# Tile 1's residual of the time mixing added by TensorE in PSUM, and another order of the later stages

### What does this kernel compute?

```python
og = groupnorm(scan(r, k, v, w)) * gn_w + gn_b
x1 = x + og * g @ Wo.T                 # time mixing with its residual
xc = _ln(x1, ln2_w, ln2_b)             # layer norm
xk2, xr2 = xc + sx2 * ffn_maa_k, xc + sx2 * ffn_maa_r
return x1 + sigmoid(xr2 @ Wfr.T) * (square(relu(xk2 @ Wfk.T)) @ Wfv.T)
```

### Which lines change?

For tile 1, TensorE first puts the residual `xB` into the bank by identity products and adds the product with Wo to it. VectorE takes the statistics of the layer norm from the bank, ScalarE copies the sum back to `xB`, and VectorE normalises `xB`. Tile 0 stays as it was. The two sets of dummy products ahead of tile 1's `cturn` (2) and `scan` 6 (7) go, and 6 come ahead of its `oturn` 0. The orders of TensorE, VectorE, ScalarE and GpSimd change in their second half.

```diff
 WARM = {
-    ("cturn", 0, 1): 2, ("mix2", 2, 0): 5, ("scan", 4, 0): 2, ("scan", 6, 1): 7, ("sum", 1, 0): 1,
+    ("mix2", 2, 0): 5, ("oturn", 0, 1): 6, ("scan", 4, 0): 2, ("sum", 1, 0): 1,
 }
...
                 elif name == "outg":
-                    pe.wait_ge(og_ok, t + 1)
-                    dense_N(kn(b5[t]), lambda k, c: tB[t][:, k, tok(c)], lambda k: w("wo", k)).then_inc(og_ps, 1)
+                    if t == 0:
+                        pe.wait_ge(og_ok, 1)
+                        dense_N(kn(b5[t]), lambda k, c: tB[t][:, k, tok(c)], lambda k: w("wo", k)).then_inc(og_ps, 1)
+                    else:
+                        pe.wait_ge(gt_sb, 2 * t + 1)
+                        for c in range(TT):
+                            into(kn(b5[t])[:, c, :], ident, xB[t][:, c, :], c == 0, False)
+                        pe.wait_ge(og_ok, 2)
+                        for c in range(TT):
+                            for k in range(2):
+                                last = into(kn(b5[t])[:, c, :], tB[t][:, k, tok(c)], w("wo", k), False, c + k == 2)
+                        last.then_inc(og_ps, 1)
...
+                elif name == "norm2" and t:
+                    act.wait_ge(bn_a["B"][t], TT)
+                    A(flat(xB[t][:, :, :]), b5[t][:, :], ACT.Copy).then_inc(x1_ok, 1)
...
                 elif name == "norm2":
                     dve.wait_ge(og_ps, t + 1)
-                    V.tensor_tensor(xB[t][:, :, :], kn(b5[t]), xB[t][:, :, :], ALU.add).then_inc(x1_ok, 1)
-                    dve.wait_ge(x1_ok, t + 1)
-                    layer_stats("B", t, xB[t])
+                    if t == 0:
+                        V.tensor_tensor(xB[t][:, :, :], kn(b5[t]), xB[t][:, :, :], ALU.add).then_inc(x1_ok, 1)
+                        dve.wait_ge(x1_ok, t + 1)
+                    layer_stats("B", t, kn(b5[t]) if t else xB[t])
                     dve.wait_ge(rs_b["B"][t], 1)
+                    if t:
+                        dve.wait_ge(x1_ok, TILES)
                     layer_norm("B", t, b3[t], xB[t]).then_inc(hc_ok, 1)
```

More of the change, by code:

```diff
@@ L113 @@
     "PE": (
-        "AAAAWaAaAAAAAaAaAAAAAaAAaBaBAaBBaBaaBBBBaWBBBBBBBBBaaBBBBBBBaBBBBaaBBBBBaWBBBBbBbKBbbKbbaKbbbbCbbbbb"
-        "CbbbCCbbbbbbCCbkbCbbbCbbbCbbbbkkbMbCbCcMCcccCbcCcCccCcmcmccCcccCccc"
+        "AAAAWaAaAAAAAaAaAAAAAaAAaBaBAaBBaBaaBBBBaWBBBBBBBBBaaBBBBBBBaBBBBaaBBBBBaWBBBBbBbKBbbKbbKbbbCbbabbbb"
+        "CbCbCbbbbbbbbCkCbbCbbCbMMbbbCbbbkCbbkbbCcCcccCcCcCccCcmcmccCCcccccc"
     ),
     "DVE": (
-        "AAAAAAAWaAAAAWaaAAaAAAaAaAABaaBBBaBaBaBBBaBBaBKBBKBaaBBBBBBBBBBBBBBBBBBaBaBBBaaWBBbBbbbkbbbbbCbCbMbb"
-        "bbbCbbbbCbbCbbCbbbbbbbCbCbbbCbCbmkbKbMkbccCCcCcCcccCcCcCcccccmCcccc"
+        "AAAAAAAWaAAAAWaaAAaAAAaAaAABaaBBBaBaBaBBBaBBaBKBBKBaaBBBBBBBBBBBBBBBBBBaBaBBBaaWBBbBbbbMmMbkbbbCbbbC"
+        "mbCbbbbbbbbCbbCbbCkbbbbbbbCCbbCKbbbbbbCbkcCcCccCcCccCcCccccccCCcccc"
     ),
     "ACT": (
-        "AAAAAaAAAAAaAaWAAaAaAAAAWaBaAaaBBaaBBBBBBBBBBBBBaBBBBBBBaBBBBaBBBaBBBaBBBBaBbaabbbBBbbKKbMKbbbCMbbbb"
-        "bbbbbCbbbbCbbbCbmCWCbbCbbCbkCbbbbbkkbCCcCccbcCcCccCbcCcmcccCCcccccc"
+        "AAAAAaAAAAAaAaWAAaAaAAAAWaBaAaaBBaaBBBBBBBBBBBBBaBBBBBBBaBBBBaBBBaBBBaBBBBaBbaabbbBBbbKKKbbbMCMbbbbb"
+        "bbbbbbbbbbWCCbbCbCmbkCbbbCbbCmbCbbkCbbkbbCcCcccCcCccCCCCccccccccccc"
     ),
@@ L126 @@
         "AAaAAAAAAAAaAAAAAAAaWWAaaaaCaaABaKBBKaBaBacKaBBBBBCCcCBaBBBBBBBBBBBBcBcBBBWkBBkBkBBBCBBcBBBaBaaabBbb"
-        "bbbbbCbbbbbbbbbMMbCbcbbbbmbbbbbbbmbbcbbbbCbbbCbCCCcCccCcCCccccCCccc"
+        "CbMMbbbbmbbCbbbbbbmbbbbbcbbbbbbbbbbCbcbbbbbbbCCbCCCccCccCccCCCccccc"
     ),
```

### What does the profiler show before the change?

How to read it: one execution, slowest core, us unless ns; L and a number is a source line. 1 busy time by engine, 2 the same in 40 slices (tenths; PEclk the granted TensorE clock), 3 DMA queues, 4 the chain that set the end, 5 groups by cost and what they waited for, 6 DMA issues and landing times. The chain is left out here.

```text
span 230.1 us, 4304 instructions; the slowest of 8 cores (225.7 to 230.1 us)
## 1 busy us (share of the span) xinstructions
PE 206.6 (90%) x1738; PEld 153.9 (67%) x1738; DVE 143.7 (62%) x299; ACT 87.0 (38%) x188; POOL 65.9 (29%) x75
## 2 busy tenths in 40 slices
PE   7669989889979999999897999997799799899991
PEld 7438757668866778777575668874566469655871
DVE  0211964744934971589588683599857695535985
ACT  2232327165349015633003344634046535415420
POOL 8000030140013214266602242246710154023902
PEclk9997999999999999999999999999999999999998
DMA  6999999100005000000000000000000000000011
GB/s 137 194 349 301 306 290 254 32 3 0 3 0 182 6 0 0 0 3 0 0 0 4 1 0 0 3 0 0 3 1 0 4 0 0 3 0 3 0 48 46
DMA packets 5236, 12.51 MB, mean 54 GB/s; under 512 B 2272, under 2 KB 3168, under 8 KB 4704
## 3 DMA queue, kind: packets, MB, share of 16 engines
q1 hardware_dynamic: 5216, 12.23, 18.1%
HBM read 11.71 MB, written 0.52 MB: 53 GB/s over the span
## 5 line engine op out<-in xcount | busy, mean ns | idle before, releaser
L1258 POOL TENSOR_TENSOR region<-region 128x512 f32<-128x512 f32 x16 | 20.3, 1272 | 20.1 <-DVE region L1498 20.0
L532 PE MATMUL pw<-region,wb 128*128 128x256 f32 x96 | 23.1, 387 | 0.0
L532 PEld LDWEIGHTS pw<-region,wb 128*128 128x128 f32 x96 | 17.4, 190 | 4.3 <-issue 2.3
L1498 DVE TENSOR_TENSOR_SCAN region<-pw,region 128x256 f32<-128x256 f32 x32 | 19.9, 668 | 0.0
L1314 DVE RECIPROCAL region<-pw 128x256 f32<-128x256 f32 x8 | 14.0, 1751 | 8.9 <-PE pw L558 8.8
L1305 DVE TENSOR_REDUCE mx<-pw 128x8 f32<-128x1024 f32 (+1 forms) x10 | 12.2, 1216 | 10.7 <-PE pw L558 10.7
L558 PEld LDWEIGHTS pw<-region 128*32 128x32 f32 (+1 forms) x448 | 13.9, 142 | 6.0 <-issue 3.9
L558 PE MATMUL pw<-region 128*32 128x64 f32 (+2 forms) x448 | 17.2, 263 | 0.2 <-DVE region L1308 0.2
L617 PE MATMUL pw<-wa,region 128*128 128x128 f32 x128 | 15.8, 274 | 1.2 <-ACT region L1038 0.6
L617 PEld LDWEIGHTS pw<-wa,region 128*128 128x128 f32 x128 | 14.1, 141 | 3.0 <-issue 2.0
L1271 POOL TENSOR_TENSOR region<-region,mx 128x1024 f32<-128x1024 f32 x6 | 11.2, 1903 | 14.4 <-DVE mx L1305 14.4
(11 more groups left out here) (180 smaller groups left out, 383.4 us busy)
## 6 DMA issues: line engine op xcount, KB each, us to landing
wb<-in_wb SPq DMA_DIRECT2D x1, 2240.0 KB, 16.7
wb<-in_wb SPq DMA_DIRECT2D x1, 2112.0 KB, 21.7
wb<-in_wb SPq DMA_DIRECT2D x1, 1152.0 KB, 25.1
hT<-in_h SPq DMA_DIRECT2D x2, 512.0 KB, 9.1
region<-in_nat SPq DMA_DIRECT2D x1, 1024.0 KB, 4.8
wa<-in_wa SPq DMA_DIRECT2D x1, 824.0 KB, 12.0
rows<-in_rows SPq DMA_DIRECT2D x1, 640.0 KB, 11.5
region<-in_x SPq DMA_DIRECT2D x2, 256.0 KB, 17.0
```

Source lines behind the costliest of these rows:

```text
L532: last = mm(out[:, m, :], weight(k)[:, m * P:(m + 1) * P], rhs(k), start=(k == 0), stop=(k == 1))
L1258: G.tensor_tensor(ab[t][i % 4][:, :, :, :], st[t][i % 2][:, :, :, :], r, ALU.mult).then_inc(pd_ok[t], 1)
L1498: last = V.tensor_tensor_scan(st[t][i % 2][:, j, :, :].rearrange("p b s -> p (b s)"), kn(b5[t])[:, i // 4, :], ab[t][i % 4][:, j, :, :].re ...
```

### How long did it take before?

| | us |
|---|---|
| three runs | 232.41, 236.48, 250.54 |
| their median | 236.48 |
| the profiled execution's own time | 231.97 |
| its span on the slowest core | 230.1 |
| spans of the eight cores | 225.7 to 230.1 |
| TensorE busy in that span | 206.6 (90%) |
| VectorE busy | 143.7 (62%) |
| ScalarE busy | 87.0 (38%) |
| GpSimd busy | 65.9 (29%) |

### What happened to the run time?

New time over old: 1.0132, so slower.

The changed kernel is slower: the ratio to the kernel before is 1.0132, with a 95% interval of 1.0079 to 1.0186, about 3.1 us of 232.

The account below looks back on a forecast made before the run. Bound by tile 1's time-mixing chain, then by TensorE itself. Saving 0.70 us and losing 0.26 us gives 0.44 us, with masks and dummies gaining nothing: from 232.4 to about 231.9 us, range 229.6 to 235.8 us.

Parts of the forecast that it names:

- fewer dummy products are no gain either, for they ran in idle time: Dropped dummy products on TensorE: they had run in idle time, so removing them was counted as no gain.
- the gain ahead of cturn would carry through to the end: Behind 181.92 us TensorE keeps the same work and order, so the chain's gain should reach the end, once.
- the strongest way to the other side: Late masks plus clock at 1.2 GHz for a quarter of 17.42 us: 4.4 us more, 238 us; slower chance 0.06.
- masks that come late: In that rival, masks stand in front of the last sum of tile 1's scan, making it 1.0 to 2.0 us late.
- What bounds the kernel: Tile 1's dependent time-mixing chain up to 181.92 us; behind it TensorE itself, busy 17.42 of 18.00 us.
- The sum of the chain: Tile 1's time-mixing chain up to cturn: 0.70 us off, 0.26 us on, so 0.44 us saved.
- VectorE's sum: The residual sum after outg leaves the chain, 0.70 us saved; statistics start as soon as outg ends.
- a later product with Wo: Before outg: k3's 1.13 us and identity products' 0.86 us replace q3's 1.73 us, so outg starts 0.26 us later.
- ScalarE's copy: After outg: runs beside GpSimd's inverse root and should be done before VectorE wants xB.

### Why the change made the kernel slower, and where the prediction failed

**The main cause is TensorE's clock, lost when two dummy products were dropped.** The change took away 2 dummy products (4 instructions, 1.13 us) that TensorE ran while it waited for the normalised tile ahead of cturn, the transposition that opens tile 1's feed-forward. Without them it stood 1.90 us, its granted clock fell from 2.4 to 1.2 GHz on six of eight cores, and stayed low for about 3 us on one of them and 10 to 14 us on the five others. From cturn to the last products those six cores took 44.1 to 49.0 us, where the kernel before takes 42.5 on every core. The slowest core sets the time, 1.3% more. With these two dummies put back, and nothing else, the changed kernel takes 0.9934 of the kernel before (0.9903 to 0.9965) and no core falls. With them taken out of the kernel before, and nothing else, it takes 1.023 (1.0166 to 1.0294) and five cores fall in the trace. The other dummy products that the change dropped or moved, ahead of stage 6 of tile 1's scan and of the first transposition of its output, are dropped and moved in the first of these two runs as well, and cost nothing that it shows.

The Trainium skill (TensorE: Matmul & The Clock Gate, Part 1, "What's actually happening") has the low clock as the default state, from which activity releases the array. The trace agrees in part: the clock was at 0.50 of full speed behind the wait and at 1.00 again later, but before it rose TensorE was busy for 6.00 of 6.00 us on the slowest core and still had 0.50.

**The step that failed** is "fewer dummy products are no gain either, for they ran in idle time". They did run in idle time, and putting them back moves cturn by nothing. But that was taken to mean that dropping them costs nothing, and so that the gain ahead of cturn would carry through to the end. What failed is the price of nothing: without them the clock fell, and the stretch behind cturn took 1.6 to 6.5 us longer on six cores. The fall of the clock did stand in the prediction as the strongest way to the other side, at 4.4 us and together with masks that come late, within a chance of 0.06 for over 2% slower. Its size was about right: 4.9 us on three cores, 6.5 on two. Its chance was far too low, and no row was given for it. The trace of before showed TensorE waiting 1.56 us there behind dummies of 1.13 us, so 2.6 us of standing without them; what the clock would do in that wait was settled by the small chance alone.

That the undisturbed time, 235.1 to 235.3 us, still came out within the stated 229.6 to 235.8 us, and within 2%, is luck: a gain twice as large as forecast and a loss that was not counted stand against each other.

**The other half of that rival, masks that hold up the last sum of the scan by 1.0 to 2.0 us, did not come.** From the first product of tile 1's time mixing (mix1) to that sum it took 39.76 us in the kernel before and 39.81 in the kernel after, on a core whose clock did not fall.

**What bounds the kernel** was said rightly: ahead of cturn the chain of the time mixing, behind it TensorE's own work. Where the clock stays full, cturn to the last products takes 42.5 us in the kernel before, in the kernel after and in every variant run, so what the chain gains comes off the end once.

**The sum of the chain was too small:** 0.44 us was forecast from mix1 to cturn (0.70 for VectorE's sum less 0.26 for a later product with Wo), 0.95 was measured. The terms, by a core of the kernel after whose clock did not fall (core 3). First its timeline from gturn, the transposition ahead of the product with Wo (outg), to VectorE's norm. Behind gturn (L545) stand k3, the keys of tile 1's last attention (L969), then the identity products (L558 from xB) and outg (L558 from wb):

```profile
171.16 0.66 PE L545 MATMUL pw<-wa,region 128*128 128x128 f32 x4 [0.49 <-DVE region L1525]
...
171.65 1.03 PE L969 MATMUL pw<-hT,wb 128*128 128x256 f32 x4
...
172.52 1.03 PE L558 MATMUL pw<-xB,wa 128*128 128x256 f32 x4
...
173.38 1.89 PE L558 MATMUL pw<-wb,region 128*128 128x256 f32 x8
...
175.31 0.76 DVE L1338 BATCH_NORM_STATS2 bns_B<-pw 128x6 f32<-128x256 f32 x2 [2.19 <-PE pw L558]
...
176.10 0.60 ACT L1162 ACTIVATE xB<-pw 128x512 f32<-128x512 f32 x1 [1.45 <-DVE bns_B L1338]
...
176.64 0.70 POOL L1235 TENSOR_TENSOR rstd_B<-vtmp_B,power 128x2 f32<-128x2 f32 x1
177.38 0.73 DVE L1351 TENSOR_SCALAR region<-xB,mv_B,rstd_B 128x256 f32<-128x256 f32 x2 [1.09 <-POOL rstd_B L1235]
```

The same three places in the kernel before, gturn, q3 (a product of tile 0's last attention) and outg:

```profile
174.10 0.66 PE L545 MATMUL pw<-wa,region 128*128 128x128 f32 x4
174.59 1.89 PE L532 MATMUL pw<-region,wb 128*128 128x256 f32 x8
176.32 1.89 PE L539 MATMUL pw<-wb,region 128*128 128x256 f32 x8
```

- VectorE's sum of 0.70 us goes, as forecast: from the start of outg to cturn it was 5.60 us (176.32 to 181.92) and is 4.88 (173.38 to 178.26), 0.72 less. ScalarE's copy ends at 176.70 us and VectorE wants the sum at 177.38, so the copy is hidden, as forecast. Statistics from PSUM take 0.76 us, from SBUF they took 0.75.
- The identity products were to push outg back by 0.26 us; they push it back by nothing. gturn to outg is 2.22 us in both kernels (174.10 to 176.32, now 171.16 to 173.38). The mis-sized term is k3: 1.13 us is the length of its row, which overlaps the next one; from its start to the next start it takes 0.87. So k3 and the identity products together, 0.87 + 0.86, fill the 1.73 us that q3 had filled from start to start. With the new residual alone, in the old orders, q3 stayed in that place: the gap became 2.60 us, and mix1 to cturn took 55.14 us for 54.92, 0.22 more. The new residual gains only with the new order.
- A term that was not forecast, 0.23 us: a transposition of tile 0 (x3turn, 0.50 us from start to start) stood ahead of the product that ends tile 1's scan (L872) and now stands behind it; that product itself takes 0.27 us longer.

That last term by the last sum of the scan and ScalarE's square that follows it, in the kernel before:

```profile
166.76 0.64 PE L558 MATMUL pw<-region,wb 128*32 128x256 f32 x8 [0.98 <-POOL region L1258]
...
168.92 0.60 ACT L1144 ACTIVATE region<-pw 128x512 f32<-128x512 f32 x1 [0.24 <-PE pw L872]
```

and in the kernel after, on the same core:

```profile
164.10 0.64 PE L558 MATMUL pw<-region,wb 128*32 128x256 f32 x8 [0.65 <-POOL region L1272]
...
166.03 0.60 ACT L1154 ACTIVATE region<-pw 128x512 f32<-128x512 f32 x1 [8.01 <-PE pw L872]
```

2.16 us became 1.93. The two gains, 0.72 and 0.23, make the 0.95 us; 0.05 more is lost ahead of the last sum and 0.05 gained between the square and gturn.

**What stays open:** why two cores of the kernel after, and three of the kernel before without the dummies, kept their clock at the same wait, and why one in each had it back early. It is not bound to a core: core 2 fell in the profiled execution (mean clock 0.969), and in the other undisturbed one it had 0.999. Whether one dummy product would do, and what the new order gains with the old residual, was not tried.

### What carries over to other kernels?

That a wait is idle does not make the dummy products in it free to drop: read the granted clock behind the wait, not only the time of the wait, and price the loss with the TensorE work that follows without a gap (here 4.9 to 6.5 us on five cores, for 1.13 us of dummies). When a chain is shortened, try the old dummies first and take them out one set at a time, with the clock of every core beside it. Where products follow each other, take a row's cost from start to start, not from its length (0.87 us against 1.03 to 1.13 for k3).

### What did the runs show of the hardware?

The clock stayed at 1.2 GHz although TensorE was busy without a gap: 6.00 of 6.00 us from 182 to 188 us on the slowest core, with the masks (64 rows) and the scores (32 rows). It was back at 2.4 GHz only after 191 us, some 3 us into the products of 128 rows that began at 188.36 us. So behind a wait of 1.90 us there were 10 us at the low clock there, and nearly 14 us on cores 0 and 4. On core 1 it was back after about 3 us, amid the masks and scores (us by us, the granted clock before the last two columns), so the few rows alone do not explain it:

```profile
181.00:182.00 1.00, 1.00 (x5) 0.67 (x5) 0.75 (x5) 0.82 (x2) 0.00 (x0) 0.50 0.06 16
...
183.00:184.00 1.00, 1.00 (x4) 0.49 (x4) 1.00 (x6) 0.00 (x0) 0.00 (x0) 0.50 0.00 0
184.00:185.00 1.00, 1.00 (x10) 0.55 (x10) 1.00 (x4) 0.00 (x0) 0.00 (x0) 0.94 0.00 0
```

How long the low clock lasts thus differs from core to core behind the same instructions. So does its start: on a core of the kernel before without the dummies the clock was already down while the wait lasted (0.50 from 178 us on, cturn at 178.54), and on the slowest core of the kernel after it was full until 181 us, 0.7 us behind the end of the wait. Cores of one die fall separately: in the same execution cores 0, 1 and 2 fell and core 3 did not, at the same wait of 1.90 us.
